# Third cross attention of a four-layer Perceiver: probabilities as TensorE weights, division after the context product

**Trace summary.** One profiled execution on the slowest core, in us unless ns is written; L12 is line 12 of the kernel. 1 busy time (PEld: TensorE's weight loads), 2 busy tenths in 40 slices (PEclk: granted clock), 3 DMA queues, 4 the chain that ended last, 5 costly groups with the idle time before them and its releaser, 6 DMA issues.

```text
span 284.3 us, 5700 instructions
## 1 busy us (share of the span) xinstructions
PE 259.4 (91%) x2227; PEld 206.8 (73%) x2227; DVE 177.5 (62%) x475; ACT 120.6 (42%) x309; POOL 47.5 (17%) x52
## 2 busy tenths in 40 slices
PE   8889979878889999899889999999899889988996
PEld 7356757647864668688767767888699468877996
DVE  1679974585648983958757966533486443453774
ACT  2488861146578754453135545504222132511220
POOL 4000200000003800000050191030000258000000
PEclk9999997999999999999999999999999997999999
DMA  6599999000000000000290000056000600000000
GB/s 166 186 419 431 405 424 387 16 0 0 2 0 0 3 3 2 0 0 2 47 385 14 2 0 0 3 178 267 0 1 2 258 3 0 2 0 0 2 1 12
DMA packets 4047, 25.78 MB, mean 91 GB/s; under 512 B 498, under 2 KB 1138, under 8 KB 2356
## 3 DMA queue, kind: packets, MB, share of 16 engines
q1 hardware_dynamic: 4020, 25.41, 22.9%
HBM read 25.34 MB, written 0.07 MB: 89 GB/s over the span
## 4 chain that ended last, share of the span: by engine, by line
PE 72%; DVE 14%; ACT 8%; issue 5%; POOL 1%; POOLq 0%; DVEq 0%; ACTq 0%
PE psum L1029 10%; PE psum L1042 7%; PE psum L788 5%; PE psum L934 5%; PE psum L803 5%; PE psum L957 4%; PE psum L816 3%; PE psum L744 3%; PE psum L948 2%; PE psum L1257 2%; PE psum L755 2%; PE psum L739 2%; PE psum L1310 2%; PE psum L1176 2%; PE psum L761 2%
## 5 line engine op out<-in xcount | busy, mean ns | idle before, releaser
L420 POOL TENSOR_TENSOR nw<-nw,minus_half 128x1 f32<-128x1 f32 x13 | 7.2, 553 | 135.4 <-DVE nw L1347 104.3
L604 ACT ACTIVATE probsT<-psum 128x256 f32<-128x256 f32 (+2 forms) x24 | 11.8, 490 | 29.1 <-PE psum L1029 29.0
L744 PE MATMUL psum<-early 128*128 128x128 f32 x172 | 23.3, 276 | 0.0
L1620 DVE SCALAR_TENSOR_TENSOR act_a<-probsT,psum 128x256 f32<-128x256 f32 (+2 forms) x24 | 13.3, 553 | 13.4 <-ACT probsT L604 12.9
L744 PEld LDWEIGHTS psum<-early 128*128 128x128 f32 x172 | 19.6, 142 | 2.2 <-issue 2.0
L803 PE MATMUL psum<-early,probs 128*128 128x128 f32 x128 | 19.0, 286 | 1.8 <-ACT kv L543 0.8
L1029 PE MATMUL psum<-xnT,f_w 128*128 128x128 f32 x160 | 20.2, 277 | 0.2 <-DVE big_a L1629 0.2
L803 PEld LDWEIGHTS psum<-early,probs 128*128 128x128 f32 x128 | 14.8, 146 | 6.7 <-ACT probs L534 3.8
L1042 PE MATMUL psum<-f_w,big_a 128*128 128x128 f32 x128 | 18.0, 279 | 1.7 <-DVE x L1637 1.5
L1029 PEld LDWEIGHTS psum<-xnT,f_w 128*128 128x128 f32 x160 | 18.9, 192 | 0.4 <-DVE big_a L1629 0.4
L572 ACT ACTIVATE probs<-psum,negmax 128x512 f32<-128x512 f32 x16 | 11.0, 689 | 17.7 <-DVE negmax L1486 16.4
(11 more groups left out here) (374 smaller groups left out, 568.1 us busy)
## 6 DMA issues: line engine op xcount, KB each, us to landing
f_w<-in_f_w SPq DMA_DIRECT2D x3, 1024.0 KB, 18.0
late<-in_late SPq DMA_DIRECT2D x1, 2952.5 KB, 12.8
f_w<-in_f_w SPq DMA_DIRECT2D x1, 2048.0 KB, 21.9
f_w<-in_f_wg SPq DMA_DIRECT2D x1, 2048.0 KB, 8.8
f_w<-in_f_wd SPq DMA_DIRECT2D x2, 1024.0 KB, 8.0
f_wg<-in_f_wg SPq DMA_DIRECT2D x1, 1536.0 KB, 28.2
f_wu<-in_f_wu SPq DMA_DIRECT2D x1, 1536.0 KB, 27.5
f_wd<-in_f_wd SPq DMA_DIRECT2D x1, 1536.0 KB, 29.2
```

What stands on the lines that cost most here:

```text
L604: act.activation(tg[:, e % 2, 0:C], banks[e % 2][:, 0:C], ACT.Tanh, scale=0.5).then_inc(tanh_ready, 1)
L744: pe.transpose(banks[bank][:, 0:T], ident, ident)
L1620: gated_at[e] = st.count(v.scalar_tensor_tensor(out=act_a[:, 0:C], in0=tg[:, e % 2, 0:C], scalar=1.0, in1=banks[e % 2][:, 0:C], op0=ALU.ad ...
```

**Old kernel.**

- median of 3 runs: 285.7 us (284.49 to 287.68)
- profiled execution, its own time: 286.18 us
- its span: 284.3 us
- busy TensorE / VectorE / ScalarE / GpSimd: 91% / 62% / 42% / 17%
- mean granted TensorE clock: 0.988
- the chain that ended last, by engine: PE 72%, DVE 14%, ACT 8%, issue 5%
- the stage 144.6 to 187.5 us: busy PE / DVE / ACT: 42.49 / 28.39 / 20.80 us of 42.9, at clock 1.00

**Reference program.**

```python
x = x + _L2_xattn_ref(_layernorm(x, axis=-1), ctx_768, ...)

q = (x @ w_q).reshape(B, SQ, N_HEADS, D_HEAD)
k = (cond @ w_k).reshape(B, SKV, N_HEADS, D_HEAD)
v = (cond @ w_v).reshape(B, SKV, N_HEADS, D_HEAD)
attn = jnp.einsum('bqhd,bkhd->bhqk', q, k) * scale
attn = jax.nn.softmax(attn, axis=-1)
out = jnp.einsum('bhqk,bkhd->bqhd', attn, v).reshape(B, SQ, N_HEADS * D_HEAD)
return out @ w_out + b_out
```

**Modification.** The four context blocks become the moving operand (96 columns) and the turned probabilities the stationary one (128 columns), so the product comes out as 128 x 96, with queries in the partitions. VectorE divides this product, not the probabilities, on its way from PSUM. TensorE turns the divided 128 x 96 tile back to 96 x 128 with one transpose, and VectorE copies four of these at a time, as before (the last group as three and one). The turn of the probabilities of a tile and what follows it are issued one step earlier; quarters 1 to 3 of the queries are issued in steps 1, 2 and 6 instead of 1 to 3, and the projection of group 2 in step 16.

```diff
+        scaled_pc = (inverse[:, :, :].rearrange("p g n -> p (g n)")[:, 0:DC], qT[:, 0:DC])
...
-        QW_BANK = (6, 7, 4, 5)
+        QW_BANK = (6, 7, 4, 4)
...
-                for i in range(NG + 2):
+                for i in range(NG + 1):
...
-                    j = i - 2
+                    j = i - 1
                     if j >= 0:
                         act.wait_ge(probsT_in_psum, g0 + j + 1)
...
                     if k == 0:
                         pe.wait_ge(weights_ready, 4)
+                    if k == 3:
+                        pe.wait_ge(qw_act, 2)
...
                 def turn_probs(i):
-                    pe.wait_ge(normal_ready, i + 1)
+                    pe.wait_ge(probs_ready, g0 + i + 1)
                     if i >= 2:
                         turned(i - 2)
                     elif i == 0:
...
                     ins.then_inc(probsT_in_psum, 1)
 
                 def weighted_context(i):
+                    b = i % B
+                    turned(i)
+                    if i == 1:
+                        pe.wait_ge(qw_dve, 1)
+                    if i >= 2:
+                        pe.wait_ge(pc_scaled, i - 1)
+                    for c in range(CK):
+                        ins = pe.matmul(banks[PC_BANK[i % 2]][:, 0:DC], probsT[:, i % 2, c * 128:(c + 1) * 128], ctxk[:, b * CK + c, :],
+                                        start=c == 0, stop=c == CK - 1)
+                    ins.then_inc(pc_in_psum, 1)
+
+                def turn_context(i):
                     b, hg = i % B, i // B
-                    turned(i)
-                    if b == 0 and hg >= 2:
-                        pe.wait_ge(pcT_ready, hg - 1)
-                    for c in range(CK):
-                        ins = pe.matmul(banks[PC_BANK[hg % 2]][0:DC, b * 128:(b + 1) * 128], ctxk[:, b * CK + c, :],
-                                        probsT[:, i % 2, c * 128:(c + 1) * 128], start=c == 0, stop=c == CK - 1, skip_group_check=True)
-                    ins.then_inc(pc_in_psum, 1)
+                    pe.wait_ge(pc_scaled, i + 1)
+                    if b == 0 and hg:
+                        pe.wait_ge(pcT_ready, hg)
+                    out = banks[0][0:DC, 0:128] if i == NG - 1 else banks[5][0:DC, b * 128:(b + 1) * 128]
+                    pe.transpose(out, scaled_pc[i % 2], ident).then_inc(pcT_in_psum, 1)
 
                 def project(hg):
-                    pe.wait_ge(pcT_ready, hg + 1)
+                    pe.wait_ge(pcT_ready, hg + 1 if hg < HG - 1 else HG + 1)
+                    if hg == 0:
+                        pe.wait_ge(qw_dve, 2)
                     for k in range(4):
                         h = 4 * hg + k
                         at = 128 * head_place(h)
...
                 for i in range(NG + 3):
                     if i < NG:
                         scores(i)
-                    if 2 <= i <= NG + 1:
-                        turn_probs(i - 2)
                     if i >= 3:
-                        weighted_context(i - 3)
-                    if 1 <= i < HG:
-                        quarter(i)
-                    if i in (8, 12):
+                        turn_context(i - 3)
+                    if 1 <= i < NG:
+                        turn_probs(i - 1)
+                    if 2 <= i < NG + 2:
+                        weighted_context(i - 2)
+                    if i == NG:
+                        turn_probs(NG - 1)
+                    if i in (1, 2, 6):
+                        quarter(i if i < 3 else 3)
+                    if i in (8, 12, 16):
                         project(i // 4 - 2)
-                project(2)
-                project(3)
+                project(HG - 1)
 
...
+                def scale_context(j):
+                    v.wait_ge(pc_in_psum, 2 * B + j + 1)
+                    if j >= 2:
+                        v.wait_ge(pcT_in_psum, j - 1)
+                    v.tensor_scalar(scaled_pc[j % 2], banks[PC_BANK[j % 2]][:, 0:DC], rden[:, j:j + 1], None, ALU.mult).then_inc(pc_scaled, 1)
+
+                def turned_context(hg, first, last, bank):
+                    v.wait_ge(pcT_in_psum, B * hg + last)
+                    out = big_c[0:DC, hg * 512:hg * 512 + 512].rearrange("p (h b q) -> p b h q", h=4, b=B)[:, first:last]
+                    v.tensor_copy(out, banks[bank][0:DC, 0:128 * (last - first)].rearrange("p (b h q) -> p b h q", h=4, b=last - first)).then_inc(pcT_ready, 1)
+
+                for i in range(NG + 3):
+                    if i >= 3:
+                        scale_context(i - 3)
                     if i < NG:
                         v.wait_ge(scores_in_psum, 2 * PAIRS + i + 1)
                         v.tensor_reduce(negmax[:, i:i + 1], banks[i % 2][:, :], AX.X, ALU.max, negate=True).then_inc(negmax_ready, 1)
...
                         j = i - 1
                         v.wait_ge(probs_ready, g0 + j + 1)
                         st.done(v.reciprocal(rden[:, j:j + 1], den[:, j:j + 1]))
-                        v.tensor_scalar(probs[:, j % 2, :], probs[:, j % 2, :], rden[:, j:j + 1], None, ALU.mult).then_inc(normal_ready, 1)
                     if i == 2:
                         bring(1)
-                    if i == 4:
+                    if i == 7:
                         bring(3)
                     if i == 5:
                         v.tensor_tensor(xb[:, :], x[:, :], row("bo2"), ALU.add)
-                    j = i - 4
-                    if j >= 0 and j % 4 == 3:
-                        hg = j // 4
-                        v.wait_ge(pc_in_psum, 2 * B + j + 1)
-                        out = big_c[0:DC, hg * 512:hg * 512 + 512].rearrange("p (h b q) -> p b h q", h=4, b=B)
-                        v.tensor_copy(out, banks[PC_BANK[hg % 2]][0:DC, :].rearrange("p (b h q) -> p b h q", h=4, b=B)).then_inc(pcT_ready, 1)
+                    if i in (6, 10, 14):
+                        turned_context(i // 4 - 1, 0, B, 5)
+                    if i == NG + 1:
+                        turned_context(HG - 1, 0, B - 1, 5)
+                    if i == NG + 2:
+                        turned_context(HG - 1, B - 1, B, 0)
                     context3_norms(i)
```

More of the change, by code:

```diff
@@ L271, in build @@
         weights_ready = sem("weights_ready")
-        normal_ready = sem("normal_ready")
+        pc_scaled = sem("pc_scaled")
+        pcT_in_psum = sem("pcT_in_psum")
         pcT_ready = sem("pcT_ready")
@@ L1482, in wide_attention @@
                                   banks[WEIGHT_ROUNDS[6][0][1][half]][0:DC, :]).then_inc(weights_ready, 1)
-                for i in range(NG + 4):
+                def scale_context(j):
[10 more added lines that the diff above has]
+                        scale_context(i - 3)
                     if i < NG:
```

**Estimate beforehand.** The prediction took TensorE to set the pace in the third cross attention, at 2.17 us a tile. Its terms, 1.8 + 0.9 + 0.3 - 0.45 = +2.5 us, gave 288.2 us, range 285.0 to 290.2.

**Effect.** The kernel now needs 1.2% more time.

The changed kernel takes 289.66 us (median of 4 runs, 289.33 to 290.06) against 286.17 us (284.49 to 287.68): ratio 1.0124, 95% interval 1.0063 to 1.0185. It is slower by about 3.5 us. A kernel's time goes with the mean clock that TensorE was granted in a run: of 23 further runs of the kernel before most took 284.5 to 285.0 us at 1.00, 286.0 to 287.0 at 0.988 and 287.1 to 287.9 at 0.986. At 0.988 the changed kernel took 290.0 and 290.1 us. Within the spread of the runs that is the whole difference.

The account below looks back on a forecast made before the run.

Parts of the forecast that it names:

- No gain from streaming 96 columns under 128-column weights: Third cross attention, context product: loading 128-wide weights sets a floor of about 0.11 us a pass; product stays near 0.87 us.
- strongest rival: Context product: 96 columns stream in 96/128 of the time, 0.65 us, saving 3.5 us, ending at 284.7; no separate chance given.
- One transpose a tile at 0.11 us, 1.8 us: Third cross attention, each tile: one more transpose on TensorE costs 0.11 us, 1.8 us for 16 tiles.
- 0.9 us idle at the start, from turning the probabilities a step sooner: Attention's start: first turn, now ahead of a query quarter, waits for the first exponential's sum; TensorE idles about 0.9 us.
- 0.45 us back, since the division that had stretched to 1.54 us beside GpSimd goes: Beside GpSimd: the 512-column division that had held up a turn goes, giving back some 0.45 us.
- 0.3 us in the tail, behind the last scores: Attention's end: product, division and turn back lie uncovered, but the third projection moves into a wait; estimated +0.3 us.
- The likeliest bracket named, within 1%: Whole kernel: time within 1% of the kernel before, chance 0.52; slower by over 1% had 0.38, faster 0.10.

**Why the prediction was right in direction and about 1 us short.**

The main cause is the transpose back that each tile now needs, with nothing gained to pay for it: with the turns of the probabilities put back a step, leaving out the 16 transposes and the waits on them took the time from 290.06 to 287.13 us, and the attention from 46.29 to 43.41 us. That is 2.9 us, where the whole change costs 3.6 there. With its turns a step sooner the changed kernel was not run without its transposes.

- **No gain from streaming 96 columns under 128-column weights: right.** The product's eight passes take 0.87 us before (96-column weights, 128 streamed) and after (128-column weights, 96 streamed). With only 32 columns streamed the step kept its 2.30 us and the kernel took 290.03 us. With both widths at 96, in the old layout, the passes took 0.68 us and the kernel 284.02 us. In these four pairs of widths a pass goes by the larger of the two: 0.87/8 = 0.109 us for 128, 0.68/8 = 0.085 for 96. The rows from which the prediction took this floor, eight passes with 128, 64 or 32 columns streamed at nearly the same time, also fitted a fixed price of a pass; the 0.68 us rules that out. Its strongest rival, 96 columns streaming in 96/128 of the time and 284.7 us, fails by the 0.87 us (and lay below the range that the prediction gave, 285.0 to 290.2). The Trainium skill, "TensorE: Matmul & The Clock Gate", section "LDWEIGHTS (loading the stationary operand)", gives a weight load as its columns divided by 1.2 in ns, whatever the rows; by estimate from it, 107 ns for 128 columns and 80 for 96. The trace agrees for 128 columns, with 109 ns where 96 streamed; for 96 columns no run shows a load by itself, since at least as many columns streamed under it each time (85 ns with 96).
- **One transpose a tile at 0.11 us, 1.8 us: right.** The chain shows 0.11 us in each step. The scores, which followed a product of 128 streamed columns in 0.86 us, now take 0.89. The step grew from 2.17 to 2.30 us; without the transposes it was 2.19, so some 0.02 us of it belong to the new operands.
- **0.9 us idle at the start, from turning the probabilities a step sooner: right in size (0.82), but not a price of turning sooner as a whole.** With the turns put back one step the start lost nothing, yet the kernel took 290.06 us against 289.66: the middle was 0.34 us longer (its chain goes through VectorE's copies of a query quarter and of the turned product, which then fell into one step) and the end 0.59 us, since one more tile's work stood behind the last scores.
- **0.45 us back, since the division that had stretched to 1.54 us beside GpSimd goes: right.** The two steps around that division took 171.60 - 166.78 = 4.82 us before, 0.48 more than twice 2.17. The middle part would have grown by 12 x 0.13 = 1.56 us by the step alone; it grew by 1.02, and the 0.5 us between is about what this wait had cost.
- **0.3 us in the tail, behind the last scores: this term failed.** The prediction called it an estimate and gave no terms. The tail lost 1.75 us: four transposes, 0.44, which the first term had counted, and 1.3 us of waits. The prediction saw that no scores hide the way from product to transpose, but let the third projection, moved into a wait, pay for most of it. That projection fills the wait for ScalarE's copy of the last turned probabilities; TensorE still stands idle 0.47 us ahead of the transpose of tile 13, 0.41 ahead of that of tile 15 and 0.38 ahead of the last projection.

The prediction's sum was 1.8 + 0.9 + 0.3 - 0.45 = 2.5 us, on a median before of 285.7 us that is now 286.17. The sum with start and tail as measured, 1.8 + 0.8 + 1.3 - 0.45 = 3.45 us, is the measured 3.5. The likeliest bracket named, within 1%, was missed by that term: the ratio is 1.0124, with an interval that reaches from 1.0063 to 1.0185.

**What to carry to other kernels.**

Before operands are swapped to stream fewer columns, compare the widths of weights and stream: where each load of weights served one short pass, here the larger of the two set its time, and a swap of 96 and 128 moved nothing. A transpose added to undo the new layout is then paid in full in every step of a stage that TensorE bounds, as the 0.11 us were here. Price the last tiles apart from the steady step: a way product, division, transpose, copy that is covered by the next tile's scores in the loop stands open behind the last of them.

**What the runs showed of the hardware that was not expected.**

A shortened pass can hide its price in its neighbour: with 32 columns streamed the product seems to fall from 0.87 to 0.81 us, but the scores behind it rise from 0.89 to 0.94. Groups in a chain are to be added up before one of them is called faster.

The division of 128 x 96 out of PSUM was not stretched beside GpSimd, where the one of 128 x 512 within SBUF had taken 1.54 us instead of 0.49, and 2.03 with 96 query columns. In the timeline of the changed kernel one of the new divisions falls into GpSimd's busy stretch:

```profile
169.52 3.90 POOL L456 TENSOR_TENSOR kv<-kv,n 128x1024 f32<-128x1024 f32 x2
...
171.57 0.32 DVE L1506 TENSOR_SCALAR inverse<-psum,rden 128x96 f32<-128x96 f32 x1
```

Its 0.32 us is the same as ahead of that stretch. Whether the source in PSUM or the smaller size keeps it short was not tried.
